# New orders of work in a fused stage of top-k attention, filter and feed-forward on one core

### What is the reference?

```python
Q = (x_text @ Wq).reshape(Bb, Tt, H, DH)            # H = 4, DH = 32
K = (x_vision @ Wk).reshape(Bb, Gg, H, DH)
scores = jnp.einsum('bthd,bghd->bhtg', Q, K) / np.sqrt(DH).astype(np.float32)
topv, topi = jax.lax.top_k(scores, K_TOP)           # 32 of 64
probs = jax.nn.softmax(topv, axis=-1)
attn = jnp.zeros_like(scores).at[bi, hi, ti, topi].set(probs)
attn_mean = attn.mean(axis=1)
c_t = jnp.einsum('btg,bgd->btd', attn_mean, V)
x = layernorm(x_text, g_norm_in, b_norm_in)
scale_in, shift_in = jnp.split(c_t @ W_film_in + b_film_in, 2, axis=-1)
x = x * (1.0 + mod_gate * scale_in) + mod_gate * shift_in
y = s4d(x, ...)                                     # a filter along the 64 tokens, one per channel
scale_out, shift_out = jnp.split(c_t @ W_film_out + b_film_out, 2, axis=-1)
y = y * (1.0 + mod_gate * scale_out) + mod_gate * shift_out
xt = x_text + y
h = layernorm(xt, g_ffn, b_ffn)
h = jax.nn.gelu(h @ W1 + b1, approximate=False) @ W2 + b2
return layernorm(xt + h, g_norm_out, b_norm_out)
```

### What does the change do?

It reorders work on four engines. No operation is added or taken out.

- ScalarE: the copies of a filter piece (`filtered`) move from the end of step x to step x+1, behind `selection`; `norm` moves from the end of an even step to the next step, behind those copies; `front` comes ahead of `keep_turned` and `last_norm`; `keep_mean` ahead of `take`; `keep_attended` ahead of `gelus`.
- TensorE: `front` ahead of `turn`, `mean` ahead of `scores`, `attend` ahead of `hidden`; the ring's order follows.
- VectorE: the work on the filtered quad (`out_scale` to `first_means`) moves from behind rounds 0 to 5 to behind rounds 3 to 6; `in_scale` and `in_shift` move one round earlier.
- GpSimd: the reciprocal deviation of the filtered quad moves to the end of the step.

```diff
@@ evicted_by_scalar
-        if q is not None:
-            order.add("turned", q)
         if half_there(x + 2):
             for k in FRONT[odd]:
                 order.add(*k, (x + 2) // 2)
         if q is not None:
+            order.add("turned", q)
             for c in range(4):
                 order.add("hidden", q, c)
@@ TensorE
+                front(x + 2)
                 turning = quad_at(x, TURNED)
                 if turning is not None:
                     turn(turning)
-                front(x + 2)
+                mean(x - 1)
                 scores(x + 1)
-                mean(x - 1)
+                attend(x - 1)
                 if turning is not None:
                     hidden(turning)
-                attend(x - 1)
                 if piece:
                     filter_tokens(*piece)
@@ ScalarE
-                piece = filter_piece(x)
                 selection(x - 1)
+                piece = filter_piece(x - 1)
+                if piece:
+                    filtered(*piece)
+                turning = quad_at(x, TURNED)
+                if turning is not None:
+                    norm(turning)
                 q = quad_at(x, -2)
                 if q is not None:
                     normed_x(q)
-                turning = quad_at(x, TURNED)
+                front(x + 2)
                 if turning is not None:
                     keep_turned(turning)
                 q = quad_at(x, LAST)
                 if q is not None:
                     last_norm(q)
-                front(x + 2)
                 exps(x)
+                keep_mean(x - 1)
                 take(x + 1)
-                keep_mean(x - 1)
+                keep_attended(x - 1)
                 if turning is not None:
                     gelus(turning)
-                keep_attended(x - 1)
-                if piece:
-                    filtered(*piece)
-                q = quad_at(x, FILTERED)
-                if q is not None:
-                    norm(q)
@@ GpSimd
-                q = quad_at(x, FILTERED)
-                if q is not None:
-                    rstd_and_bias(mv1[:, q % 2, :, :], nbf[:, q % 2, :, :], first_stats, first_rstd, q)
...
                 if q is not None:
                     weigh(q)
+                q = quad_at(x, FILTERED)
+                if q is not None:
+                    rstd_and_bias(mv1[:, q % 2, :, :], nbf[:, q % 2, :, :], first_stats, first_rstd, q)
@@ VectorE, between(x, i)
                 if i == 0:
-                    if out is not None:
-                        out_scale(out)
                     if back is not None:
                         second(back)
                 if i == 1:
-                    if out is not None:
-                        out_shift(out)
                     if back is not None:
                         last_stats_of(back)
...
                 if i == 3:
                     inverse(x - 1)
                     if out is not None:
-                        first(out)
+                        out_scale(out)
                 if i == 4:
                     if out is not None:
-                        first_stats_of(out)
+                        out_shift(out)
                     if ahead is not None:
                         stats_of(ahead)
+                    in_scale(x - 2)
                 if i == 5:
                     if out is not None:
-                        first_means(out)
+                        first(out)
                     if ahead is not None:
                         means_of(ahead)
-                    in_scale(x - 2)
+                    in_shift(x - 2)
                 if i == 6:
-                    in_shift(x - 2)
+                    if out is not None:
+                        first_stats_of(out)
+                        first_means(out)
```

### What did one profiled run look like?

One profiled execution on the slowest core, in us unless ns is written; L12 is line 12 of the kernel. 1 busy time (PEld: TensorE's weight loads), 2 busy tenths in 40 slices (PEclk: granted clock), 3 DMA queues, 4 the chain that ended last, 5 costly groups with the idle time before them and its releaser, 6 DMA issues. The chain is left out here.

```text
span 1484.2 us, 33968 instructions
## 1 busy us (share of the span) xinstructions
PE 1193.3 (80%) x12415; PEld 829.7 (56%) x12415; DVE 1039.1 (70%) x4876; ACT 804.2 (54%) x1499; POOL 468.4 (32%) x672
## 2 busy tenths in 40 slices
PE   1878999999996396659586788988888888888855
PEld 0456666666664342213473466766666666676633
DVE  1488666666668687979665986969696969684226
ACT  1455555556553157959444444666666666655441
POOL 0122233232322100000005533446464646453260
PEclk9999999999998599879896656879788878777876
DMA  7000000000000530000000720200010101000000
GB/s 196 26 15 25 15 25 16 15 27 14 27 15 1 69 45 0 0 0 0 1 11 6 93 39 2 56 2 20 2 27 2 27 2 33 3 10 8 16 27 6
DMA packets 66867, 34.22 MB, mean 23 GB/s; under 512 B 38635, under 2 KB 62645, under 8 KB 66709
## 3 DMA queue, kind: packets, MB, share of 16 engines
q1 hardware_dynamic: 66708, 32.14, 10.5%
HBM read 23.55 MB, written 8.59 MB: 22 GB/s over the span
## 5 line engine op out<-in xcount | busy, mean ns | idle before, releaser
L2016 DVE MATCH_REPLACE8 sa_rest<-sa_m,sa_rest 128x64 f32<-128x64 f32 x768 | 150.4, 209 | 0.0
L834 DVE TENSOR_TENSOR at_sd<-at_s,at_mk 128x512 f32<-128x512 f32 x64 | 44.2, 690 | 122.2 <-PE at_s L684 121.9
L783 POOL TENSOR_TENSOR at_pr<-at_sd,at_sm 128x512 f32<-128x512 f32 x64 | 67.1, 1049 | 181.8 <-DVE at_sm L845 181.8
L2014 DVE MAX8 sa_m<-sa_rest 128x8 f32<-128x64 f32 x768 | 106.0, 210 | 0.4
L1787 POOL TENSOR_TENSOR sa_rest<-sa_so,sa_rest 128x512 f32<-128x512 f32 x32 | 40.6, 1269 | 189.4 <-ACT sa_rest L1651 100.6
L1544 PE MATMUL sa_ring<-sa_xc,mix_tb 64*64 64x8 f32 x4096 | 89.5, 224 | 9.5 <-issue 9.5
L752 ACT COPY at_pts<-at_pt 128x512 f32<-128x512 f32 x64 | 37.5, 586 | 105.9 <-PE at_pt L692 105.8
L1544 PEld LDWEIGHTS sa_ring<-sa_xc,mix_tb 64*64 64x64 f32 x4096 | 87.1, 175 | 13.8 <-issue 12.1
L1566 PE MATMUL sa_d<-g_w,sa_hid 128*128 128x128 f32 x512 | 73.7, 312 | 18.6 <-DVE sa_xq L1913 16.1
L684 PEld LDWEIGHTS at_s<-at_kt,at_qt 64*64 64x64 f32 x2048 | 65.5, 136 | 37.8 <-ACT at_vq L666 11.7
L1566 PEld LDWEIGHTS sa_d<-g_w,sa_hid 128*128 128x128 f32 x512 | 71.5, 226 | 26.5 <-issue 21.3
(11 more groups left out here) (305 smaller groups left out, 3181.3 us busy)
## 6 DMA issues: line engine op xcount, KB each, us to landing
at_mk<-mask_rows SPq DMA_DIRECT2D x16, 256.0 KB, 3.8
skewed_taps<-g_taps_sb SPq DMA_DIRECT2D x1, 4096.0 KB, 32.4
mix_tb<-skewed_taps SPq DMA_DIRECT2D x16, 256.0 KB, 6.9
out<-g_x SPq DMA_DIRECT2D x16, 256.0 KB, 2.6
at_ctxn<-in_ctx SPq DMA_DIRECT2D x16, 192.0 KB, 2.7
sa_ctxn<-in_ctx SPq DMA_DIRECT2D x16, 192.0 KB
g_x<-in_x SPq DMA_DIRECT2D x2, 512.0 KB, 6.1
mix_wgu<-in_L_ffn_gate_up_proj SPq DMA_DIRECT2D x1, 1024.0 KB
```

The lines of the kernel that those rows point to most:

```text
L783: pool.tensor_tensor(pr[:, t % 2, :, :], sd[:, n % DEEP, :, :], sm[:, n % DEEP, :].unsqueeze(2).to_broadcast([P, 8, SEQ]), ALU.mult).then_ ...
L2014: last = dve.max(m8[:, par, k, k8, :], src[:, k, :])
L2016: last = dve.match_replace(r[:, k, :], m8[:, par, k, k8, :], src[:, k, :], GONE)
```

### What were the times without the change?

| what | value |
|---|---|
| median time | 1481.48 us |
| time of the profiled execution | 1486.08 us |
| its span in the profile | 1484.2 us |
| first and last MAX8 of the fused stage | 795.4 us, 1348.0 us |
| VectorE busy, whole span | 1039.1 us (70%) |
| ScalarE busy, whole span | 804.2 us (54%) |
| TensorE busy, whole span | 1193.3 us (80%) |
| starts of five steps on VectorE (first MAX8 on `so`) | 1001.71, 1016.03, 1030.57, 1052.33, 1076.74 us |

### Did it help?

New time over old: 1.051, so slower.

The kernel after takes 1559.22 us (median of four, 1550.11 to 1562.0) against 1481.36 us of the kernel before: a ratio of 1.051 (95% interval 1.047 to 1.054), 78 us slower.

The account below looks back on a forecast made before the run. VectorE was taken to bound the fused stage. Per four steps, 4.8 + 1.9 - 3.0 = 3.7 us gained, eight times 29 us, with the serial tail unchanged, gave 1452 us against 1481.5, range 1415 to 1482.

Parts of the forecast that it names:

- undisturbed even step: VectorE's even step with no filter piece before it: estimated at 17.5 us in place of 14.5, gelus ending about 2 us later.
- second step behind a filter piece: Out_scale wait moves behind round 3, but gelus, selection and row sums stay late: estimated 22.5 us in place of 24.4.
- The price that was named: Attended copies precede the gelus, which end about 2 us later, ahead of the next selection: undisturbed even step loses 3.0 us.
- The gain in the step behind the first filter piece: Selection on ScalarE runs at about 1032, not 1041.14, so row sums stop waiting: 17 us in place of 21.8.
- the gain per group of four steps: VectorE's steps in the fused stage: 4.8 + 1.9 - 3.0 = 3.7 us gained per four steps, eight times 29 us.
- The sum for four steps: VectorE's four estimated steps, 14.4, 17.5, 17 and 22.5 us, a gain of 3.7 us over the kernel before.
- The strongest way to the other side: Late gelus delay selection, ScalarE's queue bounds: 16 pairs lose 4 us, eight gain 6, 1497 us; chance of slower 0.12.

### Why was the prediction wrong?

The measured outcome, 78 us slower, has one main cause. The change moved out_shift, VectorE's last reading of the filter's scale and shift, from behind round 1 to behind round 4 of an even step, and out_shift frees the PSUM bank that the feed-forward's second product (back) takes next. TensorE therefore stood in front of back, for 7.8 us in the undisturbed even step, with the next half's query products and scores behind it in its order. With back freed from that bank, by leaving out one of the two banks of the filter's scale and shift in the kernel after and in the kernel before alike, the distance between them shrank from 78 us to 1475.0 - 1463.5 = 11.5 us: the bank carries about 67 us, if the products left out are worth as much in the one kernel as in the other. With VectorE's order alone changed in the kernel before, the time was 1560.3 us, the whole loss.

- The step that failed: the prediction took 17.5 us for the undisturbed even step and 22.5 us for the second step behind a filter piece. It moved VectorE's work on the filtered quad three rounds back and put the cost of that at nothing for TensorE; what it counted in these steps was late gelus, selection and row sums and ScalarE's remaining queue. They took 25.5 and 29.4 us. The clue was in the trace of the kernel before, in a row of the waits that the prediction does not use: TensorE waited 16.1 us in front of back for out_shift, seven times. It was small, but it told that out_shift was already the last to let back go, and the change delayed just that operation by three rounds.
- What was left unpriced came twice: the stand itself, and the clock that fell during it. At 0.58 of full speed on average back took 6.4 us instead of 3.8; its busy time in the whole run rose from 73.7 to 90.0 us, and was 70.5 us with back freed.
- The bank is not all that went wrong in the second step behind a filter piece. There back waited 2.2 us, no longer than before. With back freed in both kernels that step still took 25.0 us on average against 21.3, so 3.7 us longer where a gain of 1.9 us had been estimated. Why is not shown.
- The price that was named, late gelus in front of the next selection, was right in size. The gelus ended 17.4 us into the odd step instead of 15.1, and the row sums of the next even step waited 2.5 us for the probabilities that follow the selection. With back freed in both kernels the undisturbed even step took 18.0 us on average against 14.9, so 3.1 us longer, where 3.0 had been estimated.
- The gain in the step behind the first filter piece was there: 18.8 us on average instead of 20.2, and with back freed in both kernels 14.7 us instead of 19.7, where 17 instead of 21.8 had been estimated. It comes with the orders of the other three engines (17.9 us with VectorE's old order, 22.5 us with VectorE's new order alone). That selection ahead of the filter's copies makes it was argued; no run moves selection alone.
- The steps were read off too few rows. The 14.5 us of the undisturbed even step is the shortest of five in the kernel before, which took 16.1 us on average. And the gain per group of four steps was counted eight times, where the group stands whole five times between the first and the last half; its two slow steps stand there six times.
- The sum for four steps was 71.4 us (14.4, 17.5, 17 and 22.5); with back freed it was 71.6 (17.7, 14.4, 25.1 and 14.4), in the kernel after 87.4. The agreement is luck: one step came out 2.6 us below its estimate and another 2.6 above. It is no proof that the rest of the change gains either: the same cut took 17 us from the kernel before as well, and against that the cut kernel after was still 11.5 us slower. With VectorE's old order and the other engines' new ones the time was 1514.6 us. No run here shows a gain from the new orders as a whole.
- The strongest way to the other side had been named as late gelus that push back selection in every even step, 4 us lost in each of 16 against 6 us gained in eight, at 1497 us. The direction came true, and the mechanism does not carry the main loss: with the order of mean, scores, attended copies and gelus put back the kernel still took 1552.5 us, 7 us less. What is left with the bank out of the way looks like it, even steps 3.1 and 3.7 us longer against 5.1 us gained, but no run shows that the gelus make it.

What stays open: how the 17 us of the cut in the kernel before divide between back's 16.1 us of waits and the products left out, and what makes the even steps longer with back freed; they and the shorter odd step add up to 8 of the last 11.5 us. Moving out_scale and out_shift only to rounds where back would not wait was not tried.

### What carries over to other kernels?

When an operation moves in an engine's order, list the buffers it frees as well as the values it makes, and follow the ring to the use that takes that bank next: here it was a product of another quad that shares no data with it. A small wait in the profile shows which operation comes last there, and what a delay of that operation will lengthen: here out_shift came 7.1 us later in the undisturbed even step (10.3 us into it instead of 3.2), and the wait grew by 6.3 us. An engine that works in order passes it on to what stands behind. Moving the blocked product back in the queue helps only as far as its own reader can wait: moved behind the scores, back cost the scores less, but VectorE's sum that reads it waited 72.1 us instead of 36.3, and 15 of the 78 us came back.

### What did the runs show of the hardware?

A stand of 7.8 us on TensorE cost more than its length. The granted clock averaged 0.70 while it stood and 0.58 during the 6.42 us that followed, so the 32 matmul instructions of back took 2.6 us more than the 3.81 us at full clock. In the kernel with back freed the same instructions took 3.84 us.
